# The end of an expert layer with LoRA: tile 6's products moved forward, and tile 7's last block, h and output in two halves

## The edit

The six first matmuls of tile 6 (`lora_in_products(6)`) run behind step 2 of unit 30 and no longer behind the whole unit. Its second product (`lora_out_product(6)`) runs behind the last D product and ahead of tile 7's matmuls. The last block's gelu, multiply, split and D product, and tile 7's sum, h, weighing, output and store, are done in two halves of 256 columns, each half with its own G and U bank at the end. The order on ScalarE and VectorE in the last unit is written out and differs. The constants T, SLOTS and the unit numbers are also renamed and worked out in another way (RT, RH, END, SH), with the same values for these sizes.

```diff
@@ tensor
-            unit(30, 1, "s", "s", 2, t=7, after_step=[(0, lora_in_products, (5,)), (1, lora_out_product, (5,))])
-            down(30, 1, "s", 2, 2, (sh_hi, sh_lo))
-            down(30, 1, "s", 2, 3, (sh_hi, sh_lo))
-
-            lora_in_products(6)
-            last = acc[:, cols(7)]
-            pe.wait_ge(y_done, ALL)
-            pe.matmul(G[0][:], lora_raw[:, 0:P], last, start=True, stop=True).then_inc(h_done, 1)
-            pe.matmul(U[0][:], lora_raw[:, P:2 * P], last, start=True, stop=False)
+            unit(SH + 4, 1, "s", "s", 2, t=7, after_step=[
+                (0, lora_in_products, (5,)), (1, lora_out_product, (5,)), (2, lora_in_products, (6,))])
+            down(SH + 4, 1, "s", 2, 2, (sh_hi, sh_lo))
+            c = slice(GU + (NB - 1) * H, GU + NB * H)
+            for part, p in enumerate(halves_of):
+                pe.wait_ge(alo_done, first_step(SH + 4, "s") + NB + part)
+                last = product(D[1][:, p], (sh_hi[:, c], sh_lo[:, c]), (a_hi[1][:, p], a_lo[1][:, p]),
+                               False, part == 1)
+            last.then_inc(down_done, 1)
             lora_out_product(6)
-            pe.wait_ge(hw_done, 8)
-            pe.matmul(U[0][:], lora_raw[:, 2 * P:3 * P], h_last, start=False, stop=True).then_inc(o_done, 1)
+
+            z_last = acc[:, cols(7)]
+            for part, p in enumerate(halves_of):
+                pe.wait_ge(y_done, ALL + part)
+                pe.matmul(G[part][:, p], lora_raw[:, 0:P], z_last[:, p], start=True, stop=True).then_inc(h_done, 1)
+            for part, p in enumerate(halves_of):
+                pe.matmul(U[part][:, p], lora_raw[:, P:2 * P], z_last[:, p], start=True, stop=False)
+                pe.wait_ge(hw_done, 8 + part)
+                pe.matmul(U[part][:, p], lora_raw[:, 2 * P:3 * P], h_last[:, p], start=False, stop=True
+                          ).then_inc(o_done, 1)
@@ scalar
-            unit(30, 1, between=[(0, split_h, (5,)), (1, output, (5, OB)), (2, split_z, (6,))])
-            high_part(first_step(30, "s") + NB - 1, 1)
...
+            gelu(0, 2)
+            high_part(last - 1, 1)
+            split_h(5)
+            gelu(1, 3)
+            high_part(last, 2)
+            high_part(last + 1, 3)
+            split_z(6)
+            gelu(2, 0)
+            output(5, OB)
+            high_part(last + 2, 0)
             split_h(6)
+            for p in halves_of:
+                gelu(3, 1, p)
+            for part, p in enumerate(halves_of):
+                act.wait_ge(mul_done, last + NB + part)
+                act.activation(a_hi[1][:, p], g[1][:, p], ACT.Copy).then_inc(ahi_done, 1)
             output(6, OB)
-            output(7, U[0])
+            act.wait_ge(stored[7 % OUTS], 16 * (7 // OUTS))
+            for part, p in enumerate(halves_of):
+                act.wait_ge(o_done, 8 + part)
+                act.activation(out_sb[7 % OUTS][:, p], U[part][:, p], ACT.Identity, bias=bias_sb[:, 0:1], scale=1.0
+                               ).then_inc(out_ready, 1)
@@ vector
-            unit(30, 1, between=scaled_h(0, 5) + [(1, finish_shared, (29, 0, 6, 7)), (2, split_z, (6,)),
-                                                   (2, add_pairs, (7,))])
-            low_part(first_step(30, "s") + NB - 1, 1)
-            finish_shared(30, 1, 7, 8)
...
+            multiply(1, 3)
+            finish_shared(SH + 3, 0, 6, 7)
+            low_part(last, 2)
+            split_z(6)
+            multiply(2, 0)
+            low_part(last + 1, 3)
+            add_pairs(7)
             weigh_h(6, HB, HB[:])
+            low_part(last + 2, 0)
             split_h(6)
-            weigh_h(7, G[0], h_last)
+            dve.wait_ge(up_done, last + NB)
+            for part, p in enumerate(halves_of):
+                dve.wait_ge(gelu_done, last + NB + part)
+                dve.tensor_tensor(g[1][:, p], g[1][:, p], U[1][:, p], ALU.mult).then_inc(mul_done, 1)
+            for part, p in enumerate(halves_of):
+                dve.wait_ge(ahi_done, last + NB + part)
+                dve.tensor_tensor(a_lo[1][:, p], g[1][:, p], a_hi[1][:, p].bitcast(f32), ALU.subtract
+                                  ).then_inc(alo_done, 1)
+            z_last = acc[:, cols(7)]
+            dve.wait_ge(pairs_added, 8)
+            dve.wait_ge(down_done, ALL)
+            for p in halves_of:
+                dve.tensor_tensor(z_last[:, p], D[1][:, p], z_last[:, p], ALU.add).then_inc(y_done, 1)
+            for part, p in enumerate(halves_of):
...
+                dve.wait_ge(h_done, 8 + part)
...
```

More of the change, by code:

```diff
@@ L46 @@
 TILES = B // T
-FULL = K * B // T
 HALF = E - 1
+RT, RH = 16, 8
+FULL = ((K * B + E * (RH - 1)) // RH - HALF) // 2
+STEPS = -(-B // RT)
 UNITS = HALF + FULL
-SLOTS = T * FULL + T // 2 * HALF
+END = RT * FULL + RH * HALF
+SLOTS = END + END % 2
+W = RT * S
 NB = I // P
 FIRST = 3
+SH = FIRST + UNITS
 ALL = TILES + UNITS
@@ L64 @@
 C_TRI, C_ONE, C_STEP, C_TRI8, C_B, C_TILE, C_OWN, C_IOTA, C_ID, C_END = np.cumsum(
-    [0, P, P, B // (T // 2), E * E, 1, UNITS, UNITS, SLOTS, P]).tolist()
+    [0, P, P, 2 * STEPS, E * E, 1, UNITS, UNITS, SLOTS, P]).tolist()
 C_EARLY = C_IOTA + E
@@ L76, in constants @@
     c[:, C_IOTA:C_ID] = np.arange(SLOTS)
-    steps = T * np.arange(B // T)
-    c[:, C_STEP:C_TRI8] = np.concatenate([steps, steps + T // 2])
+    steps = RT * np.arange(STEPS)
+    c[:, C_STEP:C_TRI8] = np.concatenate([steps, steps + RH])
     e = np.arange(E)
@@ L118, in moe_lora_kernel @@
         sh_lo = sb("sh_lo", [P, WC], f32r)
-        xg = [sb(f"xg{i}", [P, 2, N], f32r) for i in range(2)]
-        xg_half = sb("xg_half", [P, 2, N // 2], f32r)
+        xg = [sb(f"xg{i}", [P, 2, W], f32r) for i in range(2)]
+        xg_half = sb("xg_half", [P, 2, W // 2], f32r)
         g = [sb(f"g{i}", [P, N]) for i in range(NB)]
@@ L156, in moe_lora_kernel @@
         ident = sb("ident", [P, P], f32r)
-        more = sb("more", [P, E, B // (T // 2)])
+        more = sb("more", [P, E, 2 * STEPS])
         counts = sb("counts", [P, E])
@@ L220, in moe_lora_kernel @@
         block = ctx.enter_context(nc.Block())
+        halves_of = [slice(0, N // 2), slice(N // 2, N)]
         def cols(t, n=N):
@@ L228, in rows, with width @@
         def rows(kind):
-            return T // 2 if kind == "h" else T
+            if kind == "s":
+                return T
+            return RH if kind == "h" else RT
+        def width(kind):
+            return N if kind == "s" else W
         def steps_of(kind):
@@ L263, in first_slot @@
             if kind == "h":
-                return (v - FIRST) * (T // 4) + FULL * T
+                return half(v - FIRST) * RH + FULL * RT
             if kind == "m":
-                return (v - FIRST - 1) * (T // 2)
-            return (v - LATE + HALF) * T
+                return (v - FIRST - 1) * RH
+            return (v - LATE + HALF) * RT
         def half(r):
@@ L317, in _ @@
             fetch(LATE + 1, 1, "m")
-            with sp.Fori(LATE + 2, LATE + 7, 2) as v:
+            with sp.Fori(LATE + 2, SH - 2, 2) as v:
                 fetch(v, 0, "f")
                 fetch(v + 1, 1, "f")
-            fetch(LATE + 8, 0, "f")
-            for t in range(TILES):
+            fetch(SH - 1, 0, "f")
+            for t in range(TILES - 1):
                 sp.wait_ge(out_ready, t + 1)
                 sp.dma_start(outT[:, t * N:(t + 1) * N], out_sb[t % OUTS]).then_inc(stored[t % OUTS], 16)
+            t = TILES - 1
+            for part in range(2):
+                c = halves_of[part]
+                sp.wait_ge(out_ready, t + 1 + part)
+                sp.dma_start(outT[:, t * N:(t + 1) * N][:, c], out_sb[t % OUTS][:, c]).then_inc(stored[t % OUTS], 16)
             for i in range(OUTS):
-                sp.wait_ge(stored[i], 16 * len(range(i, TILES, OUTS)))
+                sp.wait_ge(stored[i], 16 * (len(range(i, TILES, OUTS)) + (i == t % OUTS)))
         @block.tensor
@@ L482, in _ @@
             unit(LATE - 1, 1, "m", "h", 2, buf=0)
-            with pe.Fori(LATE, LATE + 7, 2) as v:
+            with pe.Fori(LATE, SH - 2, 2) as v:
                 unit(v, 0, "f", "f", 2, buf=1)
                 unit(v + 1, 1, "f", "f", 2, buf=0)
-            unit(LATE + 8, 0, "f", "f", 2, buf=1)
-            unit(26, 1, "s", "f", 2, t=3)
+            unit(SH - 1, 0, "f", "f", 2, buf=1)
+            unit(SH, 1, "s", "f", 2, t=3)
             pe.wait_ge(lora_split, 1)
-            unit(27, 0, "s", "s", 2, t=4, after_step=[(2, lora_in_products, (0,)), (3, lora_out_product, (0,))])
@@ L491, in _ @@
-            for v in (28, 29):
-                t = 2 * (v - 28) + 1
-                unit(v, (v + 1) % 2, "s", "s", 2, t=v - 23, after_step=[
+            unit(SH + 1, 0, "s", "s", 2, t=4, after_step=[(2, lora_in_products, (0,)), (3, lora_out_product, (0,))])
+            for v in (SH + 2, SH + 3):
+                t = 2 * (v - SH) - 3
+                unit(v, (v - SH + 1) % 2, "s", "s", 2, t=v - SH + FIRST, after_step=[
```

(106 more changed lines are left out.)

## The program it belongs to

```python
# x: 128 rows of 32 tokens, width 128; cond_8: 128 x 8
rw = softmax(cond_8); w, sel = top_k(rw, 2)          # two of eight experts per row
moe = sum over the chosen experts e of w_e * mlp_e(x) # mlp: (gelu(x @ gate) * (x @ up)) @ down, inner width 512
z = x + moe + mlp_shared(x)
h = einsum('btc,erc->bter', z, As)                    # eight LoRA experts of rank 16
lora = einsum('bter,eor,be->bto', h, Bs, cond_8)
out = z + z @ W_base.T + b_base + lora * 2.0
```

## Where the time went without the edit

| what | value |
|---|---|
| median of 3 runs | 261.83 us (261.73 to 262.36) |
| profiled execution, its own time | 261.97 us |
| its span | 260.2 us |
| TensorE matmul busy | 253.0 us (97%) |
| VectorE busy | 228.8 us (88%) |
| ScalarE busy | 182.1 us (70%) |
| GpSimd busy | 154.5 us (59%) |

### Profiler output for the unedited kernel

How to read it: one execution, slowest core, us unless ns; L and a number is a source line. 1 busy time by engine, 2 the same in 40 slices (tenths; PEclk the granted TensorE clock), 3 DMA queues, 4 the chain that set the end, 5 groups by cost and what they waited for, 6 DMA issues and landing times.

```text
span 260.2 us, 5204 instructions
## 1 busy us (share of the span) xinstructions
PE 253.0 (97%) x1217; PEld 209.5 (81%) x1217; DVE 228.8 (88%) x394; ACT 182.1 (70%) x331; POOL 154.5 (59%) x468
## 2 busy tenths in 40 slices
PE   7899999999999999999999999999999999999985
PEld 6678898989898888888888888888888878888861
DVE  4987979898989898999999999999977898998882
ACT  5966768777777777777776778767755556666533
POOL 0886961859595949481666445664200999999000
PEclk9999999999999999999999999999999999999999
DMA  6835033333333333333333311330000001111102
GB/s 205 304 104 178 6 122 121 123 121 122 121 121 121 121 121 121 121 125 123 121 122 121 119 49 74 121 121 1 0 3 0 1 0 44 40 42 41 58 25 81
DMA packets 7042, 23.96 MB, mean 92 GB/s; under 512 B 1136, under 2 KB 1648, under 8 KB 7024
## 3 DMA queue, kind: packets, MB, share of 16 engines
q1 hardware_dynamic: 6880, 23.50, 26.3%
q10 hardware_dynamic: 144, 0.26, 0.4%
HBM read 21.66 MB, written 2.10 MB: 91 GB/s over the span
## 4 chain that ended last, share of the span: by engine, by line
PE 89%; DVE 4%; ACT 3%; DMA 2%; issue 1%; SPq 0%; DVEq 0%
PE D L333 9%; PE U L333 9%; PE U L334 9%; PE D L334 9%; PE U L335 9%; PE D L335 9%; PE G L333 9%; PE G L334 9%; PE G L335 9%; DMA w_raw<-shared_w 2%; PE OB L333 1%; PE OB L335 1%; PE OB L334 1%; DVE a_lo L787 1%; DVE g L799 1%
## 5 line engine op out<-in xcount | busy, mean ns | idle before, releaser
L560 ACT ACTIVATE g<-G 128x512 f32<-128x512 f32 x110 | 65.9, 599 | 46.8 <-PE G L335 31.3
L988 POOL CAST xg<-x_hl 128x64 fp32r x256 | 70.7, 330 | 33.0 <-issue 33.0
L799 DVE TENSOR_TENSOR g<-g,U 128x512 f32<-128x512 f32 x98 | 67.2, 685 | 17.2 <-PE U L335 11.6
L787 DVE TENSOR_TENSOR a_lo<-g,a_hi 128x512 fp32r<-128x512 f32 x98 | 69.8, 713 | 0.1
L547 ACT ACTIVATE a_hi<-g 128x512 fp32r<-128x512 f32 x98 | 61.1, 623 | 0.7 <-DVE g L799 0.7
L1038 POOL TENSOR_TENSOR w_raw<-y 128x32 f32 x128 | 39.1, 346 | 17.0 <-DVE y L813 17.0
L781 DVE TENSOR_TENSOR w_lo<-w_raw,w_hi 128x512 fp32r<-128x512 f32 x62 | 43.9, 708 | 0.0
L541 ACT ACTIVATE w_hi<-w_raw 128x512 fp32r<-128x512 f32 x69 | 43.0, 623 | 0.0
L333 PE MATMUL D<-a_hi,w_hi 128*128 128x512 f32 (+1 forms) x92 | 33.4, 363 | 0.0
L334 PE MATMUL D<-a_lo,w_hi 128*128 128x512 f32 (+1 forms) x92 | 32.9, 358 | 0.0
L335 PE MATMUL D<-a_hi,w_lo 128*128 128x512 f32 (+1 forms) x92 | 32.8, 357 | 0.0
(11 more groups left out here) (169 smaller groups left out, 490.8 us busy)
## 6 DMA issues: line engine op xcount, KB each, us to landing
w_raw<-skill_w SPq DMA_DIRECT2D x23, 768.0 KB, 4.3
acc<-xT SPq DMA_DIRECT2D x8, 256.0 KB, 5.9
out_dram<-w_raw SPq DMA_DIRECT2D x8, 256.0 KB, 2.0
w_raw<-shared_w SPq DMA_DIRECT2D x2, 256.0 KB, 5.1
w_raw<-shared_w ACTq DMA_DIRECT2D x1, 256.0 KB, 2.8
cond_er<-condT SPq DMA_DIRECT2D x16, 4.0 KB
const_sb<-const SPq DMA_DIRECT2D x1, 216.0 KB, 6.1
const_sb<-const SPq DMA_DIRECT2D x1, 195.5 KB, 4.9
```

The source lines that it names most:

```text
L560: act.activation(g[(ring + j) % NB][:], G[j % 2][:], ACT.Gelu_apprx_tanh).then_inc(gelu_done, 1)
L787: dve.tensor_tensor(a_lo[a][:], U[q % 2][:] if early else g[a][:], a_hi[a][:].bitcast(f32), ALU.subtract).then_inc(alo_done, 1)
L799: dve.tensor_tensor(U[j % 2][:] if early else g[a][:], g[a][:], U[j % 2][:], ALU.mult).then_inc(mul_done, 1)
L988: last = pool.tensor_copy(x[:, :, i * S:(i + 1) * S], x_hl[:, :, ds(row[i], S)])
```

## Measured

Change in run time: -0.46%.

The changed kernel took 260.60 and 260.66 us, the kernel before 261.79 us (median): the ratio is 0.9954, with a 95% interval of 0.9937 to 0.9970. Two more executions of it took 649.7 and 649.8 us and are left out; six later ones took 260.45 to 261.09 us (median 260.66), and nothing measured here says what slowed those two.

What follows compares the result with a forecast made beforehand. TensorE was taken to bound almost the whole kernel, except a chain from engine to engine in the last ten microseconds; savings there of 0.3 + 0.69 + 0.24 + 0.1, about 1.3 us, gave 260.5 us, between 259.9 and 261.2.

Steps and rivals of the forecast that it cites:

- G of tile 7 starts 0.3 us earlier: Behind the last block: tile 7's first half of G would start near 253.25 us, about 0.3 us earlier than before.
- dearer half instructions: On VectorE and ScalarE: fixed costs paid twice by halved instructions would eat half of the gain.
- Three products out of the series, 0.69 us: Behind tile 7's G: tile 6's three h products no longer stand in the series, saving 0.69 us.
- A half eviction at the end, 0.24 us: At the end of tile 7: the last eviction is only a half, some 0.24 us shorter.
- A smaller last store, 0.1 us: At the end of the kernel: the smaller last store saves perhaps 0.1 us.
- The way to a slower kernel, a late z of tile 6: At TensorE's six moved products, near 247.2: unsplit z, waiting 2 us, would give about 262.8 us; 0.4 us slack seen.

## Afterwards

### Why the prediction was right in its sum and wrong in some of its terms

It gave 260.5 us, from 259.9 to 261.2, and faster with a chance of 0.80; the kernel took 260.6 us. Its sum of 1.3 us had four terms, and the stretch in which they lie, from the h products of tile 5 to the end, lost 1.10 us.

**Main cause.** The gain comes from the halves (the last block and tile 7's end in two pieces of 256 columns) and the moved products of tile 6 together, and from a third part that wasn't named. With the new order of ScalarE's and VectorE's work in the last unit alone (z of tile 6 split ahead of the third multiply) that stretch was 0.39 us shorter than before in one trace; by its times that kernel gained 0.24 us, within the noise. On top of it the halves alone brought 0.11 us and the new place of tile 6's products alone cost 0.99 us (that kernel took 262.63 us, slower than before by 0.83), while both together brought 0.71 us. By the medians it is -0.24 us for the order and, on top of it, -0.30, +1.07 and -0.94. Whole steps behind the moved products make TensorE wait 1.18 us for the last block, as before (1.14); halves make it 0.43. And only with the products moved do the halves meet a free end: tile 6's output is evicted 2 us and stored 1.7 us before tile 7's first half instead of directly ahead of it.

**G of tile 7 starts 0.3 us earlier: wrong.** Counted from the same product of tile 5 it started at 9.08 us before and at 9.07 after. The last multiply started where it was expected, but the chain of halves behind it was taken too cheap: 0.33 us a half was estimated, and the first half of each step took 0.42 to 0.44 us on the chain (multiply 0.42, high part 0.42, low part 0.44), where a whole step took 0.69, 0.64 and 0.70 in the kernel with the moved products and no halves. So the products behind the last D product started 0.23 us later than estimated (8.32 us behind the same product of tile 5 against 252.55 - 244.46 = 8.09), and G 0.28 later (9.07 against 8.79). The prediction had named dearer half instructions as a way to lose half of the gain; they took about this term. Its own times would have given 0.45 us (253.70 - 253.25) and not 0.3; 0.3 is counted from G's start in TensorE's timeline, 253.54.

**Three products out of the series, 0.69 us: nearly right.** From G's start to the end of the last product it took 3.43 us and takes 2.85: 0.58. The rest is G itself, 0.97 us from its start to U's instead of 0.86: its first matmul waited for the first half of the sum, and the next started 0.32 us behind it where the others stand 0.22 apart. That it is a gain was right for the whole change only; the moved products alone, without halves, are the loss above.

**A half eviction at the end, 0.24 us: right.** 0.69 us became 0.47.

**A smaller last store, 0.1 us: too small.** From the last eviction's end to the end of the span 2.5 us became 2.2. With only the end put back whole (one eviction and one store of tile 7) the kernel took 261.36 us, of whose loss of 0.7 us store and eviction together show 0.5 in the trace. This term also holds what the prediction didn't see: with tile 6's store held back to the end, and nothing else changed, the kernel took 261.05 us, 0.39 above the change.

**The way to a slower kernel, a late z of tile 6: its slack was right.** z_lo ended at 246.59 us and TensorE reached the six products at 247.02, 0.43 us later; 0.4 was expected. (A wait of 2 us there on top of 260.5 would have given 262.5 us, not 262.8.) The real danger was another one, the moved products with whole steps: 262.63 us.

That the sum came out is in part luck: 0.3 us that G did not bring, and 0.2 more from the end than was put down.

The Trainium skill, "Perfetto Trace Analysis", section "Optimizing Scalar/DVE Operations", says that where ScalarE and VectorE aren't saturated but cause bubbles on other engines, breaking up their instructions may let work complete sooner. The traces agree with one condition: with the products moved the halves, of the end's eviction and store too, shortened the stretch by 1.70 us (16.34 to 14.64), with the products in the old place, where TensorE had other work to do behind the last block, by 0.11 (0.30 by the medians). The same section puts a fixed access cost of about 60 ns on a VectorE instruction on SBUF. With halves and the products in the old place, two halves of the low part, whose operands all lie in SBUF, took 0.75 us against 0.68 for a whole one just ahead of them: the second instruction cost 0.07, near that figure.

What stays open: how the 0.60 us that the old place costs with halves divide to the last tenth. The late store accounts for 0.24 to 0.28 by two traces; TensorE's later end (0.19) and ScalarE evicting tile 6 ahead of tile 7 (0.08) are read from one trace and weren't tried apart. Nor was it tried to put tile 6's h behind the last multiply instead of ahead of it: with the moved products that multiply starts 0.81 us behind the start of its block's last U matmul, with the products in the old place and whole steps 0.44, so up to 0.37 us might lie there, an estimate.

### What to carry to other kernels

At the end of this kernel, filling one engine's wait with work of another tile delayed the chain that it waited for; that paid only with the steps of that chain cut at the same time. So try two such steps together and not only one by one (here +0.99, -0.11 and together -0.71 us of the last stretch). Move earlier tiles' output away from the last store as well as away from the last product. Compare tails from a common mark just ahead of the change (here the start of the first h product of tile 5): it moved by up to 0.67 us between traces of kernels that are alike up to it, more than half of the effect. And set the medians beside them, as a tail is one trace's.

### What the runs showed of the hardware

Each 128 KB store of a half landed 1.7 us after its issue when the 256 KB store of tile 6 had been issued 1.7 us before the first half, and the two landed in 2.0 and 1.9 us when that store was issued 0.38 us before the first half; a 256 KB store alone landed in 2.0. In the second case the DMA engines were busy 90% or more in each of six slices of 0.225 us in a row. From the end of the last eviction to the end of the span a last store in halves then took 2.5 us, as long as a whole one, and 2.2 when the large store had gone early: here the 0.3 us of a split last store came only then.

The first matmul behind a wait of TensorE's stood about 0.1 us further ahead of the next than one without a wait: 0.34 us for D of 512 columns before (0.23 elsewhere), 0.22 for D of 256 columns after (0.12), and 0.32 for tile 7's G after (0.22).
